# Keys ahead of queries in the first stage, a regrouped scratch layout with fewer loads, a changed table of places, and 54 expert tiles instead of 56

## What was changed

The keys' projections and splits come before the queries'. The scratch is laid out (half, part, channel) for each of q and k instead of (part, channel). K is stored and loaded back as soon as its two halves are done; q follows. The loads of q take three transfers (three, two and one parts in runs of partitions) instead of six. The order of parts on the partitions is changed to suit, with the same six products. Most numbers of `PLACE` move by one or a few slots. The last stage has 54 tiles, six ahead of the loop instead of eight, and 12 passes of four in it, as before. The columns of the router in the second attention are the same in both kernels; no line of the diff is about them.

```diff
-Q_PART, K_PART = (0, 0, 1, 0, 2, 1), (0, 1, 0, 2, 0, 1)
+Q_PART, K_PART = (0, 1, 2, 0, 1, 0), (0, 0, 0, 1, 1, 2)
+Q_RUNS = ((0, 3), (3, 2), (5, 1))
...
-XS_TILES = 56
+XS_TILES = 54
...
-    "tap0_0": -65, "tap0_1": -56, "tap1": -57, "tap2": -55, "tap3": -52, "tap4": -48, "tap5": -50,
-    "tap6": -47, "tap7": -45, "tap8": -48, "tap9": -46, "tap10": -42, "tap11": -49, "tap12": -39, "pw00": -36,
-    "pw01": -36, "pw10": -34, "pw11": -34, "fold": -31, "dfa0": -30, "dfa1": -30, "dfb0": -29, "dfb1": -29,
-    "dfb2": -29, "unfold": -28, "rs1": -28, "scaled": -27, "st2": -25, "rs2": -24, "norm": -23, "xt0": -22,
-    "xt1": -20, "hb": -6, "q0": -19, "k0": -17, "q1": -15, "k1": -13, "v0": -16, "v1": -9, "v2": -6,
-    "rb0": 15, "rb1": 28, "rb2": 41, "pj0": 45, "pj1": 47, "pj2": 51, "st3": 52, "rs3": 52, "norm3": 55,
-    "x1t0": 57, "x1t1": 58, "gate": 60, "sc": 64, "sg0": 60, "su0": 61, "sg1": 61, "su1": 62, "sct": 69,
-    "sg2": 64, "su2": 65, "sd0": 66, "sd1": 67, "sd2": 69,
+    "tap0_0": -64, "tap0_1": -57, "tap1": -57, "tap2": -56, "tap3": -51, "tap4": -49, "tap5": -48,
+    "tap6": -46, "tap7": -42, "tap8": -48, "tap9": -46, "tap10": -39, "tap11": -47, "tap12": -38, "pw00": -36,
+    "pw01": -36, "pw10": -34, "pw11": -34, "fold": -32, "dfa0": -30, "dfa1": -30, "dfb0": -29, "dfb1": -29,
+    "dfb2": -29, "unfold": -28, "rs1": -27, "scaled": -27, "st2": -25, "rs2": -24, "norm": -23, "xt0": -22,
+    "xt1": -21, "hb": -7, "q0": -17, "k0": -19, "q1": -13, "k1": -17, "v0": -15, "v1": -10, "v2": -6,
+    "rb0": 16, "rb1": 28, "rb2": 41, "pj0": 45, "pj1": 48, "pj2": 49, "st3": 50, "rs3": 50, "norm3": 55,
+    "x1t0": 57, "x1t1": 58, "gate": 60, "sc": 63, "sg0": 60, "su0": 61, "sg1": 61, "su1": 62, "sct": 69,
+    "sg2": 65, "su2": 65, "sd0": 66, "sd1": 67, "sd2": 69,
...
-SPLIT = ["q0", "k0", "q1", "k1"]
+SPLIT = ["k0", "k1", "q0", "q1"]
...
-                    for n in range(2):
-                        sp.wait_ge(part3_done, len(SPLIT) * b + 3 + n)
-                        sp.dma_start(d["qk"][n].rearrange("t (f c) s -> c (t f) s", c=DH), qkp[:, n].rearrange("c t f s -> c (t f) s")).then_inc(out_qk, 16)
-                    sp.wait_ge(out_qk, 32 * b + 32)
-                    for place, parts in enumerate(zip(Q_PART, K_PART)):
-                        for n, (dst, part) in enumerate(zip((qst, kst), parts)):
-                            sp.dma_start(dst[place * HD:(place + 1) * HD, par].rearrange("e (f h) s -> e f (h s)", f=2),
-                                         d["qk"][n, part].rearrange("(f e h) s -> e f (h s)", f=2, e=HD)).then_inc(ld_qk, 16)
+                    sp.wait_ge(part3_done, len(SPLIT) * b + 2)
+                    sp.dma_start(d["qk"][1].rearrange("f t c s -> c (f t) s"), qkp[:, 1].rearrange("c f t s -> c (f t) s")).then_inc(out_k, 16)
+                    sp.wait_ge(out_k, 16 * b + 16)
+                    for place, part in enumerate(K_PART):
+                        sp.dma_start(kst[place * HD:(place + 1) * HD, par].rearrange("e (f h) s -> e f (h s)", f=2),
+                                     d["qk"][1, :, part].rearrange("f (e h) s -> e f (h s)", e=HD)).then_inc(ld_qk, 16)
+                    sp.wait_ge(part3_done, len(SPLIT) * b + 4)
+                    sp.dma_start(d["qk"][0].rearrange("f t c s -> c (f t) s"), qkp[:, 0].rearrange("c f t s -> c (f t) s")).then_inc(out_q, 16)
+                    sp.wait_ge(out_q, 16 * b + 16)
+                    for at, many in Q_RUNS:
+                        sp.dma_start(qst[at * HD:(at + many) * HD, par].rearrange("e (f h) s -> e f (h s)", f=2),
+                                     d["qk"][0, :, 0:many].rearrange("f t (e h) s -> (t e) f (h s)", e=HD)).then_inc(ld_qk, 16)
...
-                    pe.wait_ge(ld_qk, 16 * 2 * len(Q_PART) * (b + 1))
+                    pe.wait_ge(ld_qk, 16 * (len(K_PART) + len(Q_RUNS)) * (b + 1))
...
-            for i in range(8):
+            for i in range(6):
                 step(i, i % 4, i // 4, True, i >= 1, i >= 2, i >= 3)
-            with eng.Fori(2, XT5 // 4) as k:
-                for r in range(4):
-                    step(k * 4 + r, r, k, True, True, True, True)
+            with eng.Fori(0, (XT5 - 6) // 4) as k:
+                for n in range(6, 10):
+                    step(k * 4 + n, n % 4, k + n // 4, True, True, True, True)
```

More of the change, by code:

```diff
@@ L194, in phase1 @@
         xnT = sb("xnT", [DH, 2, S])
-        qkp = sb("qkp", [DH, 2, PARTS, 2, S], BF16)
+        qkp = sb("qkp", [DH, 2, 2, PARTS, S], BF16)
         rest = sb("rest", [TT, 3, S])
@@ L235, in phase1 @@
         part1_done, part2_done, part3_done = (sem(n) for n in ("part1_done", "part2_done", "part3_done"))
-        out_qk, ld_qk = sem("out_qk"), sem("ld_qk")
+        out_q, out_k, ld_qk = sem("out_q"), sem("out_k"), sem("ld_qk")
         tap0_done, conv_done, relu_done = sem("tap0_done"), sem("conv_done"), sem("relu_done")
@@ L280, in split_places @@
             left = rest[:, SPLIT.index(name) % 3, :]
-            return *(qkp[:, "qk".index(kind), c, n, :] for c in range(PARTS)), left[0:DH, 0:S]
+            return *(qkp[:, "qk".index(kind), n, c, :] for c in range(PARTS)), left[0:DH, 0:S]
         def head(u):
@@ L486, in job @@
                 elif kind in ("q", "k"):
-                    if name == "q0":
+                    if name == SPLIT[0]:
                         pe.wait_ge(done["xt0"], b + 1)
@@ L600, in split_first @@
                 act.wait_ge(ready[name], b + 1)
-                if m == 0:
-                    ge(act, out_qk, 32 * b)
+                if name == "q0":
+                    ge(act, out_q, 16 * b)
+                if name == "k0":
+                    ge(act, out_k, 16 * b)
                 p1, p2, p3, left = split_places(name, r.parity(name))
@@ L1929, in _ @@
             for q in range(4):
-                pool.wait_ge(out_d[q], 16 * (XT5 // 4))
+                pool.wait_ge(out_d[q], 16 * len(range(q, XT5, 4)))
         @block.tensor
@@ L2124, in lay_out @@
     return d
-_SCRATCH = [("qk", (2, PARTS, D, S), BF16), ("st", (EXP, B, S), F32), ("x1", (B, SP, XROW), F32), ("h3", (B, SP, D), F32),
+_SCRATCH = [("qk", (2, 2, PARTS, DH, S), BF16), ("st", (EXP, B, S), F32), ("x1", (B, SP, XROW), F32), ("h3", (B, SP, D), F32),
             ("xs", ((XS_SPARE + 1) * 128, ROW), F32), ("lst", (EXP, SLOTS), I32)]
```

## What the kernel has to compute

```python
def _L0_attn_ref(x, qkv_w, proj_w, proj_b, rel_table):   # x: (16, 375, 192), 12 heads of 16
    qkv = (x @ qkv_w.T).reshape(B, N, 3, H, D).transpose(2, 0, 3, 1, 4)
    q, k, v = (qkv[0], qkv[1], qkv[2])
    attn = jnp.einsum('bhnd,bhmd->bhnm', q, k) * scale
    attn = attn + pos_bias.transpose(2, 0, 1)[None]
    attn = jax.nn.softmax(attn, axis=-1)
    out = jnp.einsum('bhnm,bhmd->bnhd', attn, v).reshape(B, N, C)
    return out @ proj_w.T + proj_b
...
def _L1_ffn_ref(hidden_states, router_w, wi, wo):        # 6000 tokens, 8 experts, one expert each
    probs = jax.nn.softmax(x @ router_w, axis=-1)
    p, e_idx = jnp.max(probs, axis=-1), jnp.argmax(probs, axis=-1)
    combine = jax.nn.one_hot(e_idx, E) * p[:, None]
    def body(acc, ew):
        Wi_e, Wo_e, w_e = ew
        return (acc + w_e[:, None] * (jax.nn.relu(x @ Wi_e) @ Wo_e), None)
```

## Where the time went without the edit

| | before |
|---|---|
| median of 3 runs (lowest, highest) | 2966.85 us (2966.64, 2982.72) |
| profiled execution, its own time | 2962.32 us |
| its span | 2960.4 us |
| TensorE matmul busy | 2457.3 us, 83% |
| VectorE, ScalarE, GpSimd busy | 50%, 41%, 31% |
| mean granted TensorE clock | 0.912 |
| TensorE busy in 306 to 377 us, a period of 71 us | 63.99 us |

### Profiler output for the unedited kernel

How to read it: one execution, slowest core, us unless ns; L and a number is a source line. 1 busy time by engine, 2 the same in 40 slices (tenths; PEclk the granted TensorE clock), 3 DMA queues, 4 the chain that set the end, 5 groups by cost and what they waited for, 6 DMA issues and landing times. The chain is left out here.

```text
span 2960.4 us, 57460 instructions
## 1 busy us (share of the span) xinstructions
PE 2457.3 (83%) x17942; PEld 1810.5 (61%) x17943; DVE 1487.9 (50%) x5083; ACT 1213.2 (41%) x3309; POOL 903.3 (31%) x1042
## 2 busy tenths in 40 slices
PE   3589989998889898821499999999859988849998
PEld 2466666666666666621456655666446666639998
DVE  3667767676767675457422222222227766641221
ACT  1466666666666676502411111111126555521111
POOL 0111111111111111002734445444345655531222
PEclk8799999999999999855799999999979988869999
DMA  3322323232323233000123233332410100025564
GB/s 104 55 49 55 58 53 55 54 55 52 57 53 56 53 60 50 17 17 0 54 53 76 58 72 81 74 76 53 125 19 25 36 33 32 32 81 160 169 178 129
DMA packets 136966, 189.92 MB, mean 64 GB/s; under 512 B 48717, under 2 KB 108935, under 8 KB 136466
## 3 DMA queue, kind: packets, MB, share of 16 engines
q1 hardware_dynamic: 79863, 146.75, 21.2%
q0 software_dynamic: 54848, 33.68, 6.0%
q10 hardware_dynamic: 2008, 6.53, 0.6%
HBM read 137.32 MB, written 50.16 MB: 63 GB/s over the span
## 5 line engine op out<-in xcount | busy, mean ns | idle before, releaser
L543 ACT ACTIVATE prob<-added,nmax 125x375 f32<-125x375 f32 x576 | 350.7, 609 | 104.8 <-DVE nmax L659 73.2
L551 ACT COPY pT<-psT 125x375 f32<-125x375 f32 x576 | 266.2, 463 | 186.0 <-PE psT L426 184.6
L1281 ACT ACTIVATE sg_sb<-psS 128x375 f32<-128x375 f32 x192 | 92.8, 483 | 593.7 <-PE psT L1244 593.7
L426 PE MATMUL psT<-ident,prob 125*125 125x125 f32 x1728 | 309.3, 289 | 14.3 <-ACT pT L551 14.0
L426 PEld LDWEIGHTS psT<-ident,prob 125*125 125x125 f32 x1728 | 262.8, 194 | 75.3 <-issue 41.9
L659 DVE CUSTOM_DVE_ANT_0 added<-psS,rel 125x375 f32<-125x375 f32 x384 | 209.4, 546 | 149.5 <-issue 129.4
L1304 DVE TENSOR_TENSOR hid<-sg_sb,psT 128x375 f32<-128x375 f32 x192 | 104.8, 546 | 345.7 <-ACT sg_sb L1281 345.7
L682 DVE SCALAR_TENSOR_TENSOR conv<-xin,wdw,conv 96x750 f32<-96x750 f32 x192 | 196.7, 1024 | 27.2 <-ACT conv L557 24.8
L418 PE MATMUL psS<-kst,qst 96*125 96x375 bf16 x384 | 130.5, 340 | 87.1 <-DMA kst<-qk_dram 53.3
L1191 POOL DMA_INDIRECT h_dram<-yo,idx x96 | 191.8, 1998 | 28.2 <-issue 28.2
L1256 PE MATMUL psM<-wd_sb,hid 128*125 128x192 f32 x1152 | 190.3, 326 | 0.0
(11 more groups left out here) (316 smaller groups left out, 5406.9 us busy)
## 6 DMA issues: line engine op xcount, KB each, us to landing
wi<-in_wi_dram SPq DMA_DIRECT2D x56, 576.0 KB, 4.7
qk_dram<-qkp SPq DMA_DIRECT2D x32, 421.9 KB, 3.6
qst<-qk_dram SPq DMA_DIRECT2D x96, 140.6 KB, 7.1
kst<-qk_dram SPq DMA_DIRECT2D x96, 140.6 KB, 7.8
xr<-xs_dram SPq DMA_DIRECT2D x56, 198.0 KB, 4.0
wd_sb<-in_wd_dram SPq DMA_DIRECT2D x16, 576.0 KB, 7.3
xin<-in_x_dram SPq DMA_DIRECT2D x16, 567.0 KB, 9.6
wg_sb<-in_wg_dram SPq DMA_DIRECT2D x16, 384.0 KB, 3.9
```

Of the source, the lines that this page charges most:

```text
L426: mm = pe.transpose(psT[0:TT, u % 2, kt * 128:kt * 128 + TT], prob[:, u % RING, kt * TT:(kt + 1) * TT], ident[0:TT, 0:TT])
L543: act.activation(prob[:, u % RING, :], added[:, u % 3, :], ACT.Exp, bias=nmax[:, u % 3:u % 3 + 1], scale=-1.0, accum_out=psum_row[:, u:u + ...
L551: act.copy(pT[:, u % PT_RING], turned_bank(u)).then_inc(pt_done, 1)
```

## Forecast, written ahead of the run

It took TensorE, busy 63.99 of a 71 us first-stage period, with its largest gap at batch beginnings. 60 + 5 + 10 = 75 us off 2966.85 gave about 2892, with a little taken off the gain 2895 us, range 2874 to 2927.

## On the chip

Faster: a run takes 3.3% less time than it did.

The kernel after takes 2875.93 us (median of 4 executions, 2872.61 to 2878.26), the kernel before on the same chips 2971.19 us: 95 us less, a ratio of 0.9673 with a 95% interval of 0.964 to 0.9705.

A forecast was written before the change was run, and what follows sets the result against it.

The forecast's parts named there:

- The waits, 60 us: First stage, TensorE ahead of each batch's first score matmul: the wait of 4.0 us goes at fifteen boundaries, giving 60 us.
- the row that calls one 'issue' is the same gate: At batch beginnings, a profile row labelled issue was counted with the waits for q and k: ten waits, 40.0 us.
- The path to the gate: From the last store to a batch's first score matmul: 13 to 14 us instead of 21, 7 less.
- Half the bytes behind the last store: With k's loads sent ahead, three loads with half the bytes follow the last store, landing in 8 to 9 us.
- The first fill: Start of the first stage, where the first score waited 18.21 us: some 5 us gained.
- Two tiles: Last stage, 56 tiles at 5.1 us each: two fewer save 10 us.
- Moved places: New slots for first-stage work: small added waits, a little off the gain; at worst 7 us in each of 16 rounds.

## Review

### Why the prediction was right, and where its sum was off

It forecast 2895 us, and 2875.93 us was measured; it held that a wait at each batch's beginning would go. The main cause is that wait, counted twice: TensorE stood idle for 3 to 5 us where a batch begins, and then ran the next 4 us or so largely at half clock. With the transfers alone (keys split, stored and loaded first, nine loads for twelve) the kernel took 2895.84 us for 2967.11 us, 71 of the 95 us. A batch's period fell from 73.4 to 68.3 us, 5.1 us, where 4 us had been forecast. That the total came as near as it did is partly luck, since the waits were taken 14 us too large, while 17 us of half clock and 13 us by the places were not in the sum.

- **The waits, 60 us (fifteen of 4.0 us).** The fifteen waits ahead of a batch's first score came to 59.1 us before and 13.1 us after, so 46 us were gained. The step that failed is "the row that calls one 'issue' is the same gate". Every second gap inside the loop is at its top, and belongs to the jump. With fillers there that wait for no transfer, 6.4 us of idle time stood ahead of them. After the change 2.4 to 2.8 us remain in these five places, so they shrank but didn't go.
- **The half clock, not in the sum.** Over eight batches the same 4320 matmuls took 525.41 us before and 516.61 us with the transfers alone, at a granted clock of 0.95 and 0.97: 1.1 us a batch, about 17 us in fifteen. The convolution's matmuls, which come in the slots of a batch's first scores, account for 8.4 of the 8.8 us. With three useless matmuls put into the gap of the kernel before, at eight boundaries, the clock behind it stayed at 1.00 at seven of them, and the kernel took 2955.35 us for 2965.56 us, though no score came earlier. The Trainium skill ("TensorE: Matmul & The Clock Gate", section "What's actually happening") says that the array's clock is gated by how busy the engine has recently been; the trace agrees, with 0.50 behind a gap of 3.16 us and 1.00 behind one of 1.32 us. Behind gaps of 2.4 to 2.9 us both levels occur.
- **The path to the gate, 13 to 14 us instead of 21.** After the change the store of q leaves at 475.52 us, and its last load at 480.8 us; the three loads there take 4.8 to 6.0 us to land, which makes about 11 us. The score matmul starts at 495.24 us, some 8 us later. So the path shrank by more than forecast, and the loads have slack.
- **"Half the bytes behind the last store" as the reason.** It isn't necessary. With k held back, so that all 1.7 MB follow the last store, the kernel still took 2883.47 us. With q in six loads but k early it took 2878.34 us. With both, twelve late loads, it took 2920.72 us, and with these alternating between q and k, started after both stores, 2973.36 us. Early keys or nine loads in a row each suffice nearly alone; twelve late loads that alternated were the costly arrangement, and a later start made them costlier still. That the layout in DRAM has no part in it is shown only for alternating loads, which took 16 us from the first load to the score in both layouts.
- **The first fill, 5 us.** The first score came 3.8 us earlier; its wait is still 18.45 us (18.21 us before).
- **Two tiles, 10 us.** The last stage took 287.3 us for 298.5 us, but four other profiles with 56 tiles had 292.5 to 294.9 us, so the tiles gave 8 to 9 us.
- **Moved places, taken as a small loss.** The new table alone took 2954.43 us for 2967.11 us, a gain of 13 us, with the gates still at 3.2 to 4.6 us. The forecast of 3 us taken off was of the wrong sign. In its trace the same matmuls are busy 0.7 us less a batch (519.81 for 525.41 us in eight) at an unchanged clock of 0.95, about 10 us in fifteen, and the fifteen waits came to 56.5 us instead of 59.1 us; why the matmuls are shorter isn't shown.

Summed, 71 us by the transfers, 13 by the places and 9 by the tiles make 93 us, against 95 measured, or 91 against the 2967.11 us of the call in which the parts were measured.

### What to carry to other kernels

A gap on TensorE has a price beyond its length: compare the busy time of the same matmuls and the granted clock in the microseconds behind it, here 1.1 us a batch on top of 2.9. Compare kernels that differ in nothing else, as moved work also changed the busy time. Before a wait is put to a transfer, see whether it recurs at the loop's period; a gap that a filler without any wait also has is the loop's. When several loads gate one instruction, count them and look at their order and at what their first one waits for, as well as at their bytes: the same 1.7 MB cost 8 us over the best arrangement, or nearly 100.

### What the runs showed that was not expected

- The gap at the loop's top depends on what the DMA queues do meanwhile. With q's and k's loads out of the way it was 2.4 to 2.8 us, with twelve late loads in a row 3.1 to 4.2 us, in the kernel before 4.4 to 5.2 us, and with twelve late alternating loads 5.8 to 6.9 us. That the fetch of instructions shares the DMA engines with these loads would explain it, and the profile lists queues for instructions (q8 and q14), but no run separates it.
- A transfer that nobody changed landed sooner: the next batch's input (567 KB) in 6.8 us after the change and 9.6 us before, and its issue held SyncE for 0.35 us instead of 2.1 to 3.5 us inside the loop. That a full queue ahead of it was what held it before is a guess.
- One f32 matmul of 375 columns is two matmul instructions of 0.48 us, which start 0.32 us apart. Seven of them, reckoned at 3.35 us, lasted 4.4 us at full clock, and 6.8 to 7.6 us behind the gap at the loop's top. There they came on top of a gap that they cannot fill, and the kernel lost 25 us.
